# Reordering the head of a fused mixture, gating, convolution and quantised FFN kernel, with unread f16 matmuls between f32 ones

**Profile.** How to read it: one execution, slowest core, us unless ns; L and a number is a source line. 1 busy time by engine, 2 the same in 40 slices (tenths; PEclk the granted TensorE clock), 3 DMA queues, 4 the chain that set the end, 5 groups by cost and what they waited for, 6 DMA issues and landing times.

```text
span 1062.3 us, 13438 instructions
## 1 busy us (share of the span) xinstructions
PE 879.6 (83%) x5083; PEld 475.1 (45%) x5083; DVE 755.0 (71%) x924; ACT 474.8 (45%) x483; POOL 65.1 (6%) x75
## 2 busy tenths in 40 slices
PE   7869886769999999999899998941001899999998
PEld 7658775624444444444344443420000344444443
DVE  4575778776997788779979887879979444444443
ACT  2114232344222322246567666588566444344432
POOL 1614431000000000000000000000000000000000
PEclk9969997889999999999899999975555899999999
DMA  9398798203542243245799898568994233433342
GB/s 367 152 297 278 224 290 257 51 1 109 191 185 109 99 167 119 99 179 207 294 345 358 329 389 338 208 248 338 406 427 196 59 96 97 109 99 97 103 109 67
DMA packets 59142, 214.94 MB, mean 202 GB/s; under 512 B 5664, under 2 KB 22304, under 8 KB 42464
## 3 DMA queue, kind: packets, MB, share of 16 engines
q1 hardware_dynamic: 59104, 214.46, 57.3%
HBM read 119.94 MB, written 94.50 MB: 202 GB/s over the span
## 4 chain that ended last, share of the span: by engine, by line
PE 60%; DVE 16%; issue 15%; DMA 5%; ACT 3%; POOL 0%; SPq 0%; DVEq 0%; ACTq 0%; POOLq 0%
PE bank L1629 26%; PE bank L1694 15%; PE bank L1698 7%; DMA gated_raw<-sb_arena 3%; PE bank L1642 3%; DVE sb_arena L1096 3%; PE bank L1473 2%; PE bank L1552 2%; DVE sb_st_lo L1043 2%; DVE sb_arena L1094 1%; PE bank L1646 1%; PE bank L1508 1%; DVE sb_st_hi L942 1%; DVE sb_st_lo L943 1%; PE bank L1555 1%
## 5 line engine op out<-in xcount | busy, mean ns | idle before, releaser
L1629 PE MATMUL bank<-sb_arena 128*128 128x512 f16 x1920 | 420.8, 381 | 5.1 <-ACT sb_arena L1307 4.2
L1629 PEld LDWEIGHTS bank<-sb_arena 128*128 (+1 forms) x1920 | 188.2, 98 | 232.7 <-ACT sb_arena L1307 5.4
L1694 PE MATMUL bank<-sb_wd_region,sb_arena 128*128 128x512 f16 x704 | 159.8, 384 | 10.2 <-ACT sb_arena L1406 10.2
L1289 ACT ACTIVATE sb_arena<-bank,sb_gS 128x512 f32<-128x512 f32 x88 | 60.5, 688 | 152.7 <-PE bank L1629 133.2
L1694 PEld LDWEIGHTS bank<-sb_wd_region,sb_arena 128*128 128x128 f16 x704 | 69.5, 99 | 95.4 <-ACT sb_arena L1406 10.5
L1042 DVE TENSOR_REDUCE sb_st_hi<-sb_arena 128x1 f32<-128x2048 f32 x43 | 98.0, 2280 | 4.9 <-ACT sb_arena L1289 3.1
L1043 DVE TENSOR_REDUCE sb_st_lo<-sb_arena 128x1 f32<-128x2048 f32 x43 | 97.9, 2276 | 0.0
L1159 DVE TENSOR_TENSOR sb_arena<-bank,sb_rowv 128x512 f32<-128x512 f32 x32 | 22.1, 692 | 106.5 <-PE bank L1698 106.5
L1679 PE MATMUL bank<-sb_id,sb_wd_region 128*128 128x128 f16 x88 | 10.2, 290 | 88.5 <-ACT sb_wd_region L1202 88.5
L1698 PE MATMUL bank<-sb_wd_region,sb_arena 128*128 128x512 f16 x352 | 81.2, 379 | 0.0
L1307 ACT ACTIVATE sb_arena<-bank,sb_uS 128x512 f32<-128x512 f32 x88 | 58.7, 684 | 45.9 <-PE bank L1629 45.2
(11 more groups left out here) (193 smaller groups left out, 1028.1 us busy)
## 6 DMA issues: line engine op xcount, KB each, us to landing
gate_raw<-sb_arena SPq DMA_DIRECT2D x11, 2048.0 KB, 7.5
sb_arena<-gate_raw SPq DMA_DIRECT2D x22, 1024.0 KB, 10.1
gated_raw<-sb_arena SPq DMA_DIRECT2D x20, 1024.0 KB, 7.6
sb_arena<-gated_raw SPq DMA_DIRECT2D x20, 1024.0 KB, 14.5
up_raw<-sb_arena SPq DMA_DIRECT2D x9, 2048.0 KB, 9.5
sb_arena<-up_raw SPq DMA_DIRECT2D x18, 1024.0 KB, 13.4
x_halves<-sb_arena SPq DMA_DIRECT2D x16, 520.0 KB, 3.8
sb_arena<-x_halves SPq DMA_DIRECT2D x32, 260.0 KB, 5.2
```

The source lines that it names most:

```text
L1289: A.activation(gbuf[:, slot, c * NC:(c + 1) * NC], bank[(2 * c + m if m < 2 else c) % 4][:, :], ACT.Copy, scale=gS[:, m:m + 1]).then_inc(g ...
L1629: last = T.matmul(dst, lhs, rhs_of(xh * KT + k), start=(n == 0), stop=(n == 3 * KT - 1))
L1694: T.matmul(dst, hd[:, s, i * DC:(i + 1) * DC], wdT[:, DOWN_TILES[i], wh], start=(i == 0 and wh == 0), stop=False)
```

**Starting point.**

| | before |
|---|---|
| median of 3 runs | 1064.86 us (1064.6 to 1065.03) |
| the profiled execution's own time | 1064.17 us |
| span of the profile | 1062.3 us |
| TensorE (PE) busy | 879.6 us, 83% |
| VectorE (DVE) busy | 755.0 us, 71% |
| ScalarE (ACT) busy | 474.8 us, 45% |
| GpSimd (POOL) busy | 65.1 us, 6% |
| DMA | 214.94 MB, mean 202 GB/s |
| mean granted clock of TensorE | 0.906 |

**Reference program.**

```python
def layer0(x, cond):                       # x: [128, 32, 512]
    h = gelu(gelu(cond @ W0 + b0) @ W1 + b1)
    att = softmax(h @ W2 + b2)             # 8 mixed weights
    u = einsum('boi,bih->boh', einsum('bk,koi->boi', att, weight), x) + (att @ bias_k)[:, :, None]
    logits = u @ Wr.T                      # 4 experts, top 2
    gates = softmax(keep_top2(logits))
    mid = einsum('tf,erf->ter', u, A)      # rank 16
    return sum_e(gates * einsum('ter,eor->teo', mid, B)) * 4
x1 = x + layer0(x, cond)
y = conv1d(x1, weight9, groups=4, padding=4) + (cond @ c_weight.T)[:, :, None] + bias
xq = act_qdq(y)                            # range over the whole tensor
up, gate = act_qdq(xq @ wu.T), act_qdq(xq @ wg.T)   # wu, wg, wd: 4-bit blocks of 32
gate = act_qdq(gate * fixed_qdq(sigmoid(gate)))
out = x1 + act_qdq(gate * up) @ wd.T
```

**Change tried.** The context rows are formed on VectorE before the two first additions; the second gating comes before the low halves of step 1 and before both first gate-weight quantisations. TensorE starts convolution 0 after z0 of step 3; the fifth z0 (step 4, now in bank 5), the transposes, the delta and the high halves of step 2 are placed between tiles of convolution 0. TensorE also gets 31 matmuls of 128x128 by 512 columns in f16 into bank 6, which nothing reads: 5 after the logits, 2 after the transpose of att, 1 after each of 12 z0 tiles, and 12 after the context product. Shown is all of the diff but its empty lines.

```diff
--- before.py
+++ after.py
@@ -470,7 +470,8 @@
         DELTA_BANK = (6, 7, 2, 3)
         MIX_IN = {1: 2, 3: 3}
-        Z0_AFTER = {0: (1, 5), 1: (3, 6), 2: (3, 7)}
+        Z0_AFTER = {0: {0: 4, 2: 5}, 1: {3: 6}, 2: {3: 7}}
+        GATED_AFTER, DELTA_AFTER, HIGH_AFTER = {0: 1}, {0: 2}, {0: 3}
         UNIT_AFTER = {6: 0}
         EARLY_UNIT_AFTER = {3: 0}
@@ -945,11 +946,6 @@
             dve.wait_ge(s_act, ACT_AT["sumaw"])
             z_out(0)
             gates(0)
-            for s in range(2):
-                add_delta(s)
-                x1_low(s)
             dve.wait_ge(s_pe, PE_AT["ctx"])
             ch.then(V.tensor_tensor(ctxf[0:STEPS].rearrange("p (i o) -> p i o", o=CHAN),
                                     bank[5][0:STEPS, :].rearrange("p (i o) -> p i o", o=CHAN),
@@ -957,10 +953,15 @@
             V.tensor_copy(ctxrow[0:STEPS], ctxf[0:STEPS]).then_inc(s_ev, 1)
             dve.wait_ge(s_ev, EV_AT["ctx_hi"])
             V.tensor_tensor(ctxrow[CHAN:CHAN + STEPS], ctxf[0:STEPS], ctxrow[0:STEPS], ALU.subtract).then_inc(s_ev, 1)
-            prep_gate(0)
+            add_delta(0)
+            x1_low(0)
+            add_delta(1)
             z_out(1)
             gates(1)
+            x1_low(1)
+            prep_gate(0)
             prep_gate(1)
@@ -1208,7 +1209,7 @@
             def z0_out(s):
                 act.wait_ge(s_z0, s + 1)
                 A.activation(z0s[:, s * SUP:(s + 1) * SUP].rearrange("p t n -> p (t n)"),
-                             bank[s % 2 if s < 5 else 5][:, 0:SUP * AWN], ACT.Copy).then_inc(s_z0e, 1)
+                             bank[s % 2 if s < 4 else 5][:, 0:SUP * AWN], ACT.Copy).then_inc(s_z0e, 1)
             def gates_exp(g):
                 act.wait_ge(s_d4, g + 1)
@@ -1251,20 +1252,21 @@
             x1_high(0)
             z0_out(3)
             x1_high(1)
-            z0_out(4)
             gates_exp(1)
             for s in range(STEPS):
-                if s + 2 < STEPS:
+                if 0 < s < STEPS - 2:
                     gmid_out(s + 2)
                 for t in range(SUP):
                     conv_out(s, t)
-                    if t == 1 and s + 2 < STEPS:
+                    if t == GATED_AFTER.get(s):
+                        gmid_out(s + 2)
+                    if t == HIGH_AFTER.get(s, 1) and s + 2 < STEPS:
                         x1_high(s + 2)
                     if t == 2 and s in MIX_IN:
                         gates_exp(MIX_IN[s])
-                    if Z0_AFTER.get(s, (None,))[0] == t:
-                        z0_out(Z0_AFTER[s][1])
+                    if t in Z0_AFTER.get(s, {}):
+                        z0_out(Z0_AFTER[s][t])
                     m = TURNS.get(s, {}).get(t)
                     if m is not None:
                         copy_gate(m)
@@ -1462,18 +1464,23 @@
             def z0(s, t):
                 if t == 0:
                     pe.wait_ge(s_xt[s], 16)
-                    if s >= 5:
+                    if s >= 4:
                         if s == 6:
                             pe.wait_ge(wt_copied[1], 2)
-                        if s == 7:
-                            pe.wait_ge(s_z0e, 7)
+                        if s in (5, 7):
+                            pe.wait_ge(s_z0e, s)
                     elif s >= 2:
                         pe.wait_ge(s_z0e, s - 1)
                 for k in range(KT):
-                    last = T.matmul(bank[s % 2 if s < 5 else 5][:, t * AWN:(t + 1) * AWN], xt[s][:, k, t * P:(t + 1) * P], awT[:, k],
+                    last = T.matmul(bank[s % 2 if s < 4 else 5][:, t * AWN:(t + 1) * AWN], xt[s][:, k, t * P:(t + 1) * P], awT[:, k],
                                     start=(k == 0), stop=(k == KT - 1))
                 if t == SUP - 1:
                     last.then_inc(s_z0, 1)
+            def keep_busy(n):
+                for _ in range(n):
+                    T.matmul(bank[6][:, :], sel[:, 0], sel[:, 0:4].rearrange("p s n -> p (s n)"), start=True, stop=True)
             def mixed(g):
@@ -1537,7 +1544,7 @@
                     pe.wait_ge(s_t1[s % 2], s // 2 * 64 + 64)
                 if n == 0:
                     pe.wait_ge(s_ev, EV_AT["ctx_lo"])
-                    pe.wait_ge(s_z0e, 5)
+                    pe.wait_ge(s_z0e, 4)
                 if n >= 2:
                     pe.wait_ge(s_cve, n - 1)
                 dst = bank[t % 2]
@@ -1566,14 +1573,18 @@
             T.matmul(bank[5][:, 2 * P:2 * P + MIX_K], h2T, w2, start=True, stop=False)
             T.matmul(bank[5][:, 2 * P:2 * P + MIX_K], ones[0:1, :], b2[0:1, :], start=False, stop=True)\
                 .then_inc(s_pe, 1)
+            pe.wait_ge(s_ev, EV_AT["sel"])
+            keep_busy(5)
             pe.wait_ge(s_mixp, 16)
             pe.wait_ge(s_ev, EV_AT["attexp"])
             T.matmul(bank[3][:, 0:TILES * MIX_K], cst[:, C_PICK:C_PICK + P], attexp.rearrange("p a b -> p (a b)"),
                      start=True, stop=True).then_inc(s_pe, 1)
             T.transpose(bank[7][0:MIX_K, 0:P], att, ident).then_inc(s_pe, 1)
+            keep_busy(2)
             for s in range(2):
                 for t in range(SUP):
                     z0(s, t)
+                    keep_busy(1)
             pe.wait_ge(s_act, ACT_AT["attT"])
             attT_v = attT[0:MIX_K, :].rearrange("k (q b) -> k b q", b=BPT)
             for b in range(BPT):
@@ -1586,10 +1597,12 @@
             mixed(0)
             for t in range(SUP):
                 z0(2, t)
+                keep_busy(1)
             condT_v = condT.rearrange("d (s i) -> d i s", i=H // CHAN)
             for i in range(H // CHAN):
                 last = T.matmul(bank[5][0:STEPS, i * CHAN:(i + 1) * CHAN], condT_v[:, i], cwT, start=True, stop=True)
             last.then_inc(s_pe, 1)
+            keep_busy(12)
             pe.wait_ge(s_ev, EV_AT["bT"])
             pe.wait_ge(s_act, ACT_AT["sumaw"])
             turn_gated(0)
@@ -1599,22 +1612,22 @@
             for t in range(SUP):
                 z0(3, t)
             mixed(1)
-            for t in range(SUP):
-                z0(4, t)
             for s in range(STEPS):
-                if s + 2 < STEPS:
+                if 0 < s < STEPS - 2:
                     turn_gated(s + 2)
                 for t in range(SUP):
                     convolve(s, t)
-                    if t == 0 and s + 2 < STEPS:
+                    if t == GATED_AFTER.get(s):
+                        turn_gated(s + 2)
+                    if t == DELTA_AFTER.get(s, 0) and s + 2 < STEPS:
                         delta(s + 2)
                     if t == 1 and s in MIX_IN:
                         mixed(MIX_IN[s])
-                    if Z0_AFTER.get(s, (None,))[0] == t:
+                    if t in Z0_AFTER.get(s, {}):
                         for i in range(SUP):
-                            z0(Z0_AFTER[s][1], i)
+                            z0(Z0_AFTER[s][t], i)
                     m = TURNS.get(s, {}).get(t)
                     if m is not None:
                         turn_gate(m)
```

**Outcome.** Run time went down by 0.92%.

| | before | after |
|---|---|---|
| median of 9 runs each, on the same chips | 1064.97 us (1061.47 to 1067.55) | 1053.5 us (1047.75 to 1058.19) |
| ratio, 95% interval | | 0.9908 (0.9891 to 0.9924) |
| span of the profile | 1062.3 us | 1050.8 us |
| first store of halves issued | 47.94 us | 38.58 us |
| fourth addition of delta to x begins (VectorE) | 92.07 us | 80.31 us |

The change saves 0.9%, 9.8 us by the ratio. The last lines say where: 9.4 us are won before the first store of halves, another 2.4 us by the fourth addition, and 1.0 us more up to the FFN. The FFN takes as long as before to within 1.2 us.

What follows compares the result with a forecast made beforehand. It held that in the first 100 us TensorE is not the limit, waiting on VectorE's second gating, with DMA limiting the return. About 10 us sooner, less 3 to 4 us lost, gave 6.5 us: 1058.3 us, range 1051 to 1064.5 us.

Steps and rivals of the forecast that it cites:

- 3 to 4 us lost to DMA and to halves that come late: Head of the kernel: DMA and late second halves take 3 to 4 us off the roughly 10 us gained.
- the price of the unread matmuls: TensorE before the first transpose and between z0 tiles: 31 added matmuls make the first halves leave about 4 us later.
- what the order returns: Middle of the head: convolution 0 done by the third addition near 77 us, gatings 2 and 3 about 10 us forward.
- VectorE's idle stretch ahead of the fourth addition: VectorE from 80 to 92 us, waiting for the first convolution: most of these 12 us would fill.
- the convolution was stuck behind the second gating: First convolution on TensorE: queued behind VectorE's second gating though its input was ready; can run some 10 us sooner.
- The FFN was hardly touched: After the head: the prediction said nothing there changes.
- The slower case: Steps 2 to 7 paced by DMA, not VectorE; roughly 4 us added early pass undiminished: 1068 us; slower by over 0.2%: 0.12.
- the ring of halves: Head: the ring of high, low, store and read lets perhaps 5 to 8 us reach the head's end.

**Why the prediction was right about the time and wrong about most of the way.**

The forecast was 1058.3 us with 1051 to 1064.5 us; measured were 1053.5 us. It was added up from two terms, some 10 us gained by the new order in the middle of the head, and 3 to 4 us lost to DMA and to halves that come late, with the unread matmuls put at a cost of about 4 us. Both were wrong, and their errors went in opposite directions: the order brought 2 to 3 us at the additions, and the unread matmuls brought 9 us instead of costing 4. That the time fell inside the range is luck.

**The main cause: TensorE ran its first 40 us at half rate, and the unread matmuls ended that.** The matmuls in question are z0, the f32 product of x with the experts' weights and the router's (68 columns a pass), which the first additions to x and with them the first store of halves wait for. In the kernel before, 64 f32 passes of z0 took 13.92 us and the next 32 took 7.03 us, as long as at a granted clock of 0.50 (7.04 us). With the change eight such passes and an unread matmul take 1.06 us together, and the first store of halves leaves at 38.58 us instead of 47.94 us, 9.4 us sooner. In the changed kernel without them, the 64 passes of z0 take 13.93 us again and the first store leaves at 48.39 us. Of the 9.8 us between these two kernels at the first store, 9.5 are left at the last addition, 7.6 at the start of the FFN, 6.1 in the span and 5.3 in the medians (1058.83 and 1053.5 us); what takes the rest was not traced. The unread matmuls alone, in the old order, took the kernel from 1063.87 to 1057.21 us (ratio 0.9942, interval 0.9921 to 0.9963), though in the profiled execution the rate fell back partway through z0 and the first store gained only 5.3 us.

**The step that failed first: the price of the unread matmuls.** The prediction took them for pure additions in series, 0.21 us each, and put the first halves about 4 us later. It took 3.79 us for 32 passes, measured at 48 us, as z0's speed at every place. The row for the same product at 29 us, 7.03 us, would have shown that the passes ahead of the first deltas ran at half speed; that unread matmuls would change this, no row of the kernel before could show. The term was to be +4 us and was -9.4 us.

**The step that was mis-sized: what the order returns.** Predicted were about 10 us in the middle of the head: the third addition would come near 77 us as before, the first convolution would be done by then, and VectorE's idle stretch ahead of the fourth addition would mostly fill. The first convolution does start 10.2 us sooner with the order alone (61.58 against 71.75 us). But the convolution ends at 84.7 us, long after the third addition at 78.15 us; the fourth addition comes only 2.2 us sooner and the last 2.7 us. VectorE's wait ahead of the fourth one shrank from 12.69 to 9.21 us, and the one ahead of the third grew from 1.15 to 5.41 us: together they are 14.6 us instead of 13.8, so nothing of the idle time was filled. From the start of the first convolution to the fourth delta, TensorE needed 19.1 us before (71.75 to 90.84) and 27.0 us with the new order (61.58 to 88.62). The fifth z0 product, which ran in otherwise idle time from 54.7 to 61.8 us, now stands in that stretch (4.4 us); the first tile of the convolution takes 6.2 us instead of 3.9 us, as it waits 1.8 us for the second reads of halves and then runs at half clock to its end; and 0.9 us go to a wait for ScalarE. These make 7.6 of the 7.9 us. What was taken forward met the DMA reads, and what had filled the wait was moved behind it.

**Which part of the order counts.** The prediction held that the convolution was stuck behind the second gating, and that was right: before, TensorE stood idle for 9.5 us ahead of the transposes that wait for it. With the new order, no unread matmuls and the transposes put back ahead of the convolution, it still started at 61.60 us, because the gating itself had become early enough; with VectorE's old order and the transposes behind the first tiles, it started at 61.79 us. Each cures the same wait, so they don't add up.

**The parts together.** The order alone gave 0.9951 (0.9926 to 0.9975) and the unread matmuls alone 0.9942; their product, 0.9893, agrees with the 0.9908 of both. As the intervals are 0.4 to 0.5% wide, which of the two is worth more in the median can't be told from the times. In the profiles it is the rate, less so the further one goes: 9.5 us of the 11.8 us at the fourth addition (80.31 against 92.07 us), and 7.6 of the 12.7 us at the start of the FFN, where the order alone has 5.2 us.

**What was right.** The FFN was hardly touched (844.4 and 845.6 us from its start). The slower case held that a later start would pass undiminished through the ring of halves, the chain of store, read and addition that the steps share. The start was earlier instead, and in the new order it passed through almost whole: 9.8 us at the first store and 9.5 at the last addition, with against without the unread matmuls. This is no law. With only the first seven of them the store left 4.5 us sooner than with none, and the last addition began 0.5 us sooner, as TensorE fell back to the lower rate and kept it up to the second tile of the convolution.

**What to carry to other kernels.**

Compare the duration of one and the same matmul shape at several places of the trace before pricing anything on TensorE. Here a factor of two between them (7.03 and 3.79 us) was the clock, though the clock column read 1.00 over the slow ones. If a stretch of narrow matmuls ahead of the critical transfer runs at the lower rate, a few unread matmuls in a wait before it are worth a trial: seven of them ahead of a product of 13.92 us brought it to 7.49 us. Look then at whether the rate holds up to the transfer and behind it; with these seven alone it did not, and of 4.5 us won at the store 0.45 us were left at the fourth addition. When work is moved forward out of a queue, look at what it will wait for next, and at what used to fill the wait.

**What the runs showed of the hardware that was not expected.**

- The granted clock reads 1.00 from the start of the profile, over passes that take as long as at 0.50 (7.03 and 7.04 us for 32). In the unread matmuls alone, where the rate rose and then fell, the column was right from the fall on: 0.50 from 24 to 30 us, with eight passes in 1.81 us.
- Continuous narrow f32 work did not raise the rate: TensorE was busy without a gap from 10 to 36 us in the kernel before and stayed at the lower level, while five and then two unread matmuls of 512 columns went ahead of the rise, which came by 12 us. Once it had risen, 64 narrow passes ran through at the full rate without unread ones between them (7.49 us).
- It did not take f16: f32 matmuls of 256 columns in the same places raised the rate too, at about twice the cost (5.45 us for the last twelve instead of 2.76 us).
- It stays open what holds the rate later. It fell around a wait of 0.80 us in the unread matmuls alone and one of 1.57 us with only seven, and held in the full change, where the wait there was 0.38 us. But the length of the wait cannot be all: the full change kept the rate through one of 1.96 us ahead of the second deltas (at 36.66 us, eight passes in 1.99 us on either side of it).
- In two of the kernels the longer executions have the lower mean granted clock. With only seven unread matmuls, the four shortest of ten runs (1050.09 to 1054.84 us) had 0.904 to 0.908 and the six others (1058.38 to 1062.49 us) 0.896 to 0.901; with the unread matmuls alone, the five shortest (1055.04 to 1056.02 us) had 0.905 to 0.909 and the five others (1058.39 to 1062.95 us) 0.901 to 0.904. This fits a rate that holds in some executions and falls in others, but one execution of each was profiled, so where the clock was lost in the others is not shown. The spread of the times by itself tells nothing of it: with the order alone, without any unread matmul, it is as wide (1054.50 to 1062.21 us).
